# A four-block network on one core: routed slots summed by TensorE early in the next step, placing moved behind the statistics, one 512-column bias product

**Profiler page.** One profiled execution on the slowest core, in us unless ns is written; L12 is line 12 of the kernel. 1 busy time (PEld: TensorE's weight loads), 2 busy tenths in 40 slices (PEclk: granted clock), 3 DMA queues, 4 the chain that ended last, 5 costly groups with the idle time before them and its releaser, 6 DMA issues.

```text
span 1037.6 us, 24800 instructions
## 1 busy us (share of the span) xinstructions
PE 925.7 (89%) x7911; PEld 654.4 (63%) x7911; DVE 725.1 (70%) x2128; ACT 654.9 (63%) x1433; POOL 513.8 (50%) x808
## 2 busy tenths in 40 slices
PE   2699999999999999978899888896798999999992
PEld 0244444444444444447777777774688999999991
DVE  6789888888898888625479888988853333343444
ACT  2178888888888888863578788784443444444440
POOL 5566666666665553000003665554677555555552
PEclk9889999999999999996999999987899999999997
DMA  7322223322222322006111222211455544566875
GB/s 206 95 64 65 68 66 89 84 70 71 64 66 65 106 66 64 3 4 212 52 42 63 83 80 68 70 60 32 138 168 180 168 152 154 172 212 203 275 231 167
DMA packets 91244, 111.51 MB, mean 107 GB/s; under 512 B 13524, under 2 KB 68426, under 8 KB 91120
## 3 DMA queue, kind: packets, MB, share of 16 engines
q1 hardware_dynamic: 81760, 91.82, 29.4%
q0 software_dynamic: 8640, 16.93, 4.9%
q10 hardware_dynamic: 720, 1.18, 0.4%
HBM read 29.65 MB, written 23.09 MB: 51 GB/s over the span
## 4 chain that ended last, share of the span: by engine, by line
PE 31%; DVE 17%; issue 3%; SPq 2%; DMA 2%; ACT 1%; POOL 0%; DVEq 0%; POOLq 0%; ACTq 0%
PE mix_bpt L1977 10%; PE mix_bph L1967 5%; PE mix_bpvg L1967 5%; DVE mix_stat L1402 2%; DVE mix_ST L1457 2%; PE mix_bpt L1959 1%; PE mix_bpo L1826 1%; PE mix_bpvg L1845 1%; PE mix_bpvg L1846 1%; PE mix_bph L1813 1%; DVE X L1474 1%; PE mix_bpm L1896 1%; PE mix_bpo L1828 1%; DVE mix_MM L1470 1%; DVE X L1463 1%
## 5 line engine op out<-in xcount | busy, mean ns | idle before, releaser
L599 DVE TENSOR_REDUCE attn_NM<-attn_smax 128x2 f32<-128x512 f32 x512 | 325.6, 683 | 45.5 <-PE attn_smax L729 43.2
L524 ACT ACTIVATE attn_PR<-attn_score 128x512 f32<-128x512 f32 x512 | 278.3, 599 | 58.9 <-PE attn_score L745 55.9
L1173 POOL DMA_INDIRECT sorted_rows<-mix_ZX,mix_SI x128 | 126.3, 987 | 177.2 <-issue 125.0
L1181 POOL DMA_INDIRECT results<-mix_YS,mix_IT x142 | 141.4, 996 | 112.2 <-DVE mix_IT L1712 73.3
L729 PE MATMUL attn_smax<-attn_KP,attn_QP 64*128 64x256 bf16 x1024 | 170.9, 279 | 16.5 <-DMA attn_KP<-attn_edge 13.9
L745 PE MATMUL attn_score<-attn_QP,attn_KP 64*128 64x256 bf16 x1024 | 165.4, 273 | 11.6 <-DVE attn_NM L599 8.8
L1326 ACT ACTIVATE mix_W<-mix_bph,L 128x256 f32<-128x256 f32 x142 | 59.9, 473 | 146.0 <-PE mix_bph L1967 146.0
L745 PEld LDWEIGHTS attn_score<-attn_QP,attn_KP 64*128 64x128 bf16 x1024 | 70.8, 94 | 114.8 <-ACT attn_PR L524 81.3
L1977 PEld LDWEIGHTS mix_bpt<-attn_W2T,mix_W 128*128 128x128 f32 x1136 | 137.8, 192 | 4.5 <-issue 0.9
L777 PE MATMUL attn_pv<-attn_PR,attn_V 128*32 128x256 f32 x2048 | 136.8, 385 | 2.6 <-ACT attn_PVS L532 2.0
L1977 PE MATMUL mix_bpt<-attn_W2T,mix_W 128*128 x1136 | 138.5, 275 | 0.8 <-DVE mix_YB L1719 0.8
(11 more groups left out here) (316 smaller groups left out, 1583.3 us busy)
## 6 DMA issues: line engine op xcount, KB each, us to landing
L<-attn_WX SPq DMA_DIRECT2D x71, 322.0 KB, 2.9
attn_QP<-attn_S SPq DMA_DIRECT2D x96, 128.0 KB
attn_KP<-attn_S SPq DMA_DIRECT2D x93, 128.0 KB
W2raw<-sorted_rows SPq DMA_DIRECT2D x71, 130.0 KB, 2.1
mix_W<-L SPq DMA_DIRECT2D x32, 257.0 KB
attn_w_raw<-results SPq DMA_DIRECT2D x13, 512.0 KB, 4.8
attn_w_raw<-in_L_ffn_w SPq DMA_DIRECT2D x16, 256.0 KB, 6.0
out<-X SPq DMA_DIRECT2D x7, 512.0 KB, 4.0
```

Of the source, the lines that this page charges most:

```text
L524: nc.scalar.activation(PR[:, n % PRB, :], SC[n % SCB][:, :], ACT.Exp).then_inc(exp_out, 1)
L599: nc.vector.tensor_reduce(NM[:, k % NMB, :, h ^ 1], PM[n % SCB][:, :].rearrange("p (t m) -> p t m", t=TPB), AX.X, ALU.max, negate=True).th ...
L1173: nc.gpsimd.indirect_dma_start(out=sorted_rows, out_offset=bass.IndirectOffsetOnAxis(ap=SI[:, g % ZBUFS, n, i:i + 1], axis=0), in_=ZX[:, g ...
L1181: nc.gpsimd.indirect_dma_start(out=results, out_offset=bass.IndirectOffsetOnAxis(ap=IT[:, j % OUTS, n:n + 1], axis=0), in_=YS[:, j % OUTS, ...
```

**Timings so far.**

| what | us |
|---|---|
| median of 3 runs | 1040.19 (1039.39 to 1040.78) |
| the profiled execution's own time | 1039.36 |
| its span | 1037.6 |
| PE busy in the span | 925.7 (89%) |
| DVE busy | 725.1 (70%) |
| ACT busy | 654.9 (63%) |
| POOL busy | 513.8 (50%) |
| stretch 600 to 640, inside the mixing steps: DVE busy | 35.82 of 40 |
| same stretch: PE, ACT, POOL busy | 34.93, 31.67, 22.90 of 40 |
| same stretch: granted PE clock | 1.00 |

**Task.**

```python
x = x + attention(layernorm(x))            # 16 heads
x = x + ffn(layernorm(x))                  # per batch row one of 8 experts, with a bias b2; hidden_states + 0.3 * out
x = x + rwkv(layernorm(x))                 # linear recurrence over the tokens, values and gates
x = x + routed(layernorm(x))               # per token the best 2 of 8 experts:
    logits = _ln(xf) @ router_w.T + router_b
    topw, topi = jax.lax.top_k(softmax(logits), 2)
    out = sum over the 2 of  gate * (gelu(_ln(xf) @ W1.T + B1) @ W2.T + B2)
```

**Change tried.** The running slot heads are one row `head` (8 numbers, one per expert) instead of a scanned array. `ranks` leaves complete slots in PSUM: the triangular product, three products with ones that add the totals of earlier tiles, and a one-row product that adds the head; four more products and a one-row product give the next head. It is called early in the next step, behind the routed turn. `places` copies the head, multiplies the slots from PSUM by the masks, reduces and converts; it stands behind the third norm's statistics. The token numbers (`goal`) are written by an iota on POOL for each group instead of a DVE copy. The ffn bias is one product over all 512 columns, first in its bank. Dropped declarations and the changed counts of constants are cut here.

```diff
-    N_BEST, N_PLACE = 13, 6
+    N_BEST, N_PLACE = 13, 4
...
             def scatter(g, some):
 
                 if 0 in some:
+                    if g >= ZBUFS:
+                        pool.wait_ge(scattered[g % ZBUFS], scattered_by(g - ZBUFS))
+                    else:
+                        pool.wait_ge(wo_full, E * FT // TPG)
+                    nc.gpsimd.iota(ZX[:, g % ZBUFS, :, :, C].bitcast(I32), pattern=[[TOKENS, TOP], [1, TPG]], base=g * TPG,
+                                   channel_multiplier=TILES).then_inc(goals_in, 1)
                     pool.wait_ge(placed, (g + 1) * N_PLACE)
...
                 link(nc.vector.tensor_tensor(behind[:, :], top[:, 1, :], top[:, 0, :], ALU.subtract))
-                if g >= ZBUFS:
-                    dve.wait_ge(scattered[g % ZBUFS], scattered_by(g - ZBUFS))
-                nc.vector.tensor_copy(ZX[:, g % ZBUFS, :, :, C].bitcast(I32), goal[:, :, g * TPG:(g + 1) * TPG])\
-                    .then_inc(goals_in, 1)
...
             def places(g):
...
-                nc.vector.tensor_copy(D1[:, :, 0], SX[:, :, TPG]).then_inc(run_in, 1)
                 dve.wait_ge(ranks_full, g + 1)
-                link(nc.vector.tensor_copy(D1[:, :, 1:], PM[:, 96:96 + TPG * ER].rearrange("p (t e) -> p e t", t=TPG)))
-                dve.wait_ge(run_in, g + 1)
-                link(nc.vector.tensor_tensor_scan(SX[:, :, :].rearrange("p e t -> p (e t)"),
-                                                  keep[:, :, :].rearrange("p e t -> p (e t)"),
-                                                  D1[:, :, :].rearrange("p e t -> p (e t)"), 0.0, ALU.mult, ALU.add))
-                link(nc.vector.tensor_tensor(SL[:, :, :], PM[:, 64:64 + TPG * ER].rearrange("p (t e) -> p t e", t=TPG),
-                                             SX[:, :, 0:TPG].rearrange("p e t -> p t e"), ALU.add))
-                link(nc.vector.tensor_tensor(EQ2[:, :, :, :], M[:, :, :, :],
-                                             SL[:, :, :].unsqueeze(1).to_broadcast([P, TOP, TPG, ER]), ALU.mult))
+                link(nc.vector.tensor_copy(head[:, 0, :], PM[0:1, 96:96 + ER]))
+                link(nc.vector.tensor_tensor(EQ2[:, :, :, :], M[:, :, :, :], PM[:, 64:64 + TPG * ER].rearrange(
+                    "p (t e) -> p t e", t=TPG).unsqueeze(1).to_broadcast([P, TOP, TPG, ER]), ALU.mult))
                 link(nc.vector.tensor_reduce(slot[:, :, :], EQ2[:, :, :, :], AX.X, ALU.add))
+                if g >= ZBUFS:
+                    dve.wait_ge(scattered[g % ZBUFS], scattered_by(g - ZBUFS))
                 link(nc.vector.tensor_copy(SI[:, g % ZBUFS, :, :], slot[:, :, :]))
...
                 if valid(k - 2):
                     ffn_residual(k - 2)
-                if valid(k - 6):
-                    places(k - 6)
                 if valid(k - 2):
                     norm_stats(1, k - 2)
                 if valid(k - 4):
                     rwkv_residual(k - 4)
                     norm_stats(2, k - 4)
+                if valid(k - 6):
+                    places(k - 6)
                 if norms(k) and k > 0:
                     rsqrts(k)
...
                 scan(k - 3)
-                places(k - 6)
                 if valid(k - 2):
                     ffn_residual(k - 2)
                     norm_stats(1, k - 2)
                 norm_stats(2, k - 4)
+                places(k - 6)
...
             def second_product(g):
...
+                nc.tensor.matmul(PO[:, :].rearrange("p (b t c) -> p b t c", b=BPG, t=TPB), ones[0:1, :],
+                                 BR[0:1, g % 2, :, :].unsqueeze(2).to_broadcast([1, BPG, TPB, C]), start=True, stop=False)
                 for n in range(TPG):
                     b, i = divmod(n, TPB)
                     pe.wait_ge(g_out, (g * BPG + b + 1) * FT)
                     for f in range(FT):
-                        nc.tensor.matmul(PO[:, tile_cols(n)], G[:, b, f, i * P:(i + 1) * P],
-                                              W0[:, g % 2, b, F + f * C:F + (f + 1) * C], start=(f == 0), stop=False)
-                    mm = nc.tensor.matmul(PO[:, tile_cols(n)], ones[0:1, :], BR[0:1, g % 2, b, :], start=False, stop=True)
+                        mm = nc.tensor.matmul(PO[:, tile_cols(n)], G[:, b, f, i * P:(i + 1) * P],
+                                              W0[:, g % 2, b, F + f * C:F + (f + 1) * C], start=False, stop=(n == TPG - 1 and f == FT - 1))
...
-                    if n == 1 and valid(g - 2) and with_ranks:
-                        ranks(g - 2)
...
             def ranks(g):
 
                 pe.wait_ge(masked, g + 1)
                 if g > 0:
                     pe.wait_ge(placed, g * N_PLACE)
-                m12 = M12[:, :, :].rearrange("p t e -> p (t e)")
-                nc.tensor.matmul(PM[:, 64:64 + TPG * ER], trib[:, :], m12, start=True, stop=True)
-                nc.tensor.matmul(PM[:, 96:96 + TPG * ER], onesb[:, :], m12, start=True, stop=True).then_inc(ranks_full, 1)
+
+                for t in range(TPG):
+                    out = PM[:, 64 + t * ER:64 + TPG * ER]
+                    rhs = M12[:, 0:TPG - t, :].rearrange("p t e -> p (t e)")
+                    nc.tensor.matmul(out, (onesb if t > 0 else trib)[:, :], rhs, start=(t == 0), stop=False)
+                nc.tensor.matmul(PM[:, 64:64 + TPG * ER].rearrange("p (t e) -> p t e", t=TPG), ones[0:1, :],
+                                 head[:, :, :].to_broadcast([1, TPG, ER]), start=False, stop=True)
+                for t in range(TPG):
+                    nc.tensor.matmul(PM[:, 96:96 + ER], onesb[:, :], M12[:, t, :], start=(t == 0), stop=False)
+                nc.tensor.matmul(PM[:, 96:96 + ER], ones[0:1, :], head[:, 0, :], start=False, stop=True).then_inc(ranks_full, 1)
...
                 if valid(k - 5):
                     route_turn(k - 5)
+                if valid(k - 6):
+                    ranks(k - 6)
                 if valid(k - 1):
                     first_product(k - 1)
...
                     turn_lists(0, EARLY, PT0)
-                    ranks(k - 6)
-                values_gates(k - 3, False)
+                ranks(k - 6)
+                values_gates(k - 3)
```

More of the change, by code:

```diff
@@ L914, in mixers_and_experts @@
         lcol = sb("lcol", [P, 2, ER])
-        goal = sb("goal", [P, TOP, TILES], I32)
         revi, rev, starti = sb("revi", [P, ER], I32), sb("rev", [P, ER]), sb("starti", [P, ER], I32)
@@ L937, in mixers_and_experts @@
         behind, lean = sb("behind", [P, TPG]), sb("lean", [P, TPG])
-        keep = sb("keep", [P, ER, TPG + 1])
-        D1, SX = sb("D1", [P, ER, TPG + 1]), sb("SX", [P, ER, TPG + 1])
-        SL, slot = sb("SL", [P, TPG, ER]), sb("slot", [P, TOP, TPG])
+        slot, head = sb("slot", [P, TOP, TPG]), sb("head", [1, 1, ER])
         SI = sb("SI", [P, ZBUFS, TOP, TPG], U32)
@@ L986, in mixers_and_experts @@
             sem(n) for n in "yn yt_full yt_out scanned vg_full th_out gated x_rwkv".split())
-        zn, z_copied, zt_full, zt_out, lg_full, found, masked, ranks_full, run_in, placed, goals_in, leaned, shared = (
-            sem(n) for n in "zn z_copied zt_full zt_out lg_full found masked ranks_full run_in placed goals_in leaned shared".split())
+        zn, z_copied, zt_full, zt_out, lg_full, found, masked, ranks_full, placed, goals_in, leaned, shared = (
+            sem(n) for n in "zn z_copied zt_full zt_out lg_full found masked ranks_full placed goals_in leaned shared".split())
         scattered = [sem(f"scattered{n}") for n in range(ZBUFS)]
@@ L1138, in _ @@
             nc.gpsimd.iota(starti[:, :], pattern=[[CAP, ER]], base=0, channel_multiplier=0).then_inc(consts, 1)
-            nc.gpsimd.iota(goal[:, :, :], pattern=[[TOKENS, TOP], [1, TILES]], base=0,
-                           channel_multiplier=TILES).then_inc(consts, 1)
             nc.gpsimd.memset(tri[:, :], 1.0).then_inc(consts, 1)
             nc.gpsimd.memset(ones[:, :], 1.0).then_inc(consts, 1)
-            nc.gpsimd.memset(keep[:, :, :], 1.0).then_inc(consts, 1)
             nc.gpsimd.memset(one[:, :], 1.0).then_inc(consts, 1)
@@ L1154, in _ @@
             nc.gpsimd.memset(half_[:, :], 0.5).then_inc(consts, 1)
-            pool.wait_ge(consts, 16)
+            pool.wait_ge(consts, 14)
             nc.gpsimd.affine_select(out=tri[:, :], in_=tri[:, :], compare_op=ALU.is_gt, fill=0.0, base=0,
                                     pattern=[[1, P]], channel_multiplier=-1).then_inc(consts, 1)
-            nc.gpsimd.memset(keep[:, :, 0:1], 0.0).then_inc(consts, 1)
             nc.gpsimd.memset(empty[:, :, :], 0.0).then_inc(pad_set, 1)
@@ L1271, in shares @@
                         .then_inc(shared, 1)
-            act.wait_ge(consts, 18)
+            act.wait_ge(consts, 15)
             for k in range(GROUPS + 1):
@@ L1369, in _ @@
             nc.vector.tensor_scalar(rwS[:, :], PT1[:, 2 * C:2 * C + ER], rls[:, 0:1], None, ALU.mult).then_inc(mix_set, 1)
-            dve.wait_ge(consts, 18)
+            dve.wait_ge(consts, 15)
```

(13 more changed lines are left out.)

**Estimate beforehand.** DVE's list of dependent work was taken to bound the eleven steps with placing, PE the early ones. About 8 us plus 3.5 to 4 us, the last steps cancelling out, gave about 12 us: 1028.5 us, between 1023.5 and 1034.

**Outcome.** The edit saved 0.83% of the run time.

The kernel after takes 1031.69 us (median of 6 runs, 1030.84 to 1035.48), the kernel before on the same chip 1040.49 us. The ratio is 0.9917, with a 95% interval of 0.9896 to 0.9938: 8.8 us or 0.8% faster.

A forecast was written before the change was run, and what follows sets the result against it.

The forecast's parts named there:

- the steady steps: Steps k = 6 to 16, eleven with placing: each as long as DVE's list of work, about 14 us.
- the early steps: Five steps without placing, taken as PE's, 11.25 us each: the cheaper ffn bias saves 3.5 to 4 us in all.
- the larger count: PE's ten count products for two: 1 to 1.5 us more a step, expected to stay hidden in steps 6 to 16.
- the way to 1047 us: Longer count delays activations and residual over 1 us; PE limits steps 6 to 16, about 1 us more each; slower: 0.04.
- the last steps: Residual no longer waits behind the placing, perhaps 1 us gained; three counts among the expert products give that back.
- the sum of 12 us: Total forecast gain, about 12 us: about 8 us from steps with placing, 3.5 to 4 us from those before.
- the early term: Cheaper ffn bias on PE in five steps without placing: about 0.7 us each plus filling a short wait, 3.5 to 4 us.
- the steady term: Shorter placing and no token-number copy on DVE: 0.7 to 0.8 us a step, about 8 us over eleven steps.

**Why the prediction was right, and where it was not.**

The change sums routed slots on TensorE early in the next step, shortens the placing on DVE and moves it behind the third norm's statistics, and makes the ffn bias one product of 512 columns. Forecast were 1028.5 us, within 1023.5 to 1034; measured 1031.69 us against 1040.49. The main cause of the gain is DVE's shorter list in the eleven steps with placing: they took 152.51 us before and 142.70 after, 9.8 us less, 0.89 us each.

- That in the steady steps DVE goes from operation to operation, so that a step is as long as its list: right. With three DVE operations (0.77 us) put back into each placing the step grew from 13.01 to 13.74 us and the kernel took 1043.21 us, all of the gain lost. The Trainium skill ("VectorE: DVE Perf Modes", section "Rules for kernel authors") has the same advice for chained operations: "Minimize op *count*, not sems". The trace agrees on the count: each repeated 64-element product cost 0.26 us, and the operations removed were of 8 to 40 elements.
- That this saves 0.7 to 0.8 us a step, about 8 us: somewhat small. Step by step it was 0.81 to 1.11 us. The placing itself went from 1.54 to 0.88 us, and the dropped copy of token numbers gave 0.08 us, as forecast. Not counted was the place: before, the first operation on the last statistics came 1.00 us after these began; now the placing starts 0.79 us after they began and fills the time until they are written. That is 0.2 us a step. Of these 0.94 us a little went again, as some operations behind the placing took longer (one of 12 elements 220 ns on average instead of 179); why is open.
- That the early steps, which have no placing, are PE's and the bias saves 0.7 us in each of five, 3.5 to 4 us: this step failed. The product did get cheaper, by more than forecast; bias and ffn products together went from about 4.2 to 3.1 us. But with the new bias alone in the kernel before, the time was 1038.87 us, ratio 0.9989 (0.9974 to 1.0004): 1.6 us less, by the interval at most 2.7 us. The path was wrong. The last early step (4 to 5) has a second loop of 10.95 us, scan, values and gates, tanh, residual, statistics and scales, in which the bias does not lie; in the kernel before DVE already waited 1.61 us for the tanh in it. PE's list was only 0.3 us longer, and the rest became a wait of 1.08 us for the scan. The rows of PE showed that PE had almost no idle time; that DVE waited too, hence that a loop through both was nearly as long, had to be read from DVE's rows. From step 4 to step 5 the two traces with the old bias have 11.26 and 11.27 us and the four with the new one 10.94 to 10.95.
- The same term also carried the 11.25 us of one step over to five. In the kernel before, the five are 14.06, 18.93, 13.75, 12.26 and 11.27 us long: in the first three PE also transposes the experts' weights and waits for DVE's copies of them, and the granted clock was 0.66 to 1.00 from 470 to 530 us. What the bias was worth in these steps the runs do not show. From step 0 to 5 they have 70.3 and 72.2 us with the old bias, 71.3 to 74.8 with the new: no gain to be seen there.
- That the larger count costs PE 1 to 1.5 us and stays hidden in the steady steps: right. It cost 1.00 us at a granted clock of 1.00, and PE still waits 0.85 us for the scan. With the old bias put back into the kernel after, PE's list is 12.71 us against DVE's 13.00, and the kernel took 1032.87 us. So the way to 1047 us, PE as the limit of the steady steps, did not come about.
- That the last steps gain 1 us and lose as much: about right, but not isolated. From step 16 to the first second product of the experts it was 48.1 us before and 49.5 after. The ffn residual came earlier, as forecast (10.2 instead of 12.4 us after DVE wrote the norms' scales in step 16); the counts from there on took 1.0 to 1.5 us each where two products had taken about 0.05.

So the sum of 12 us was 3 us too high: the early term of 3.5 to 4 us was almost absent, and the steady term was 1.8 us larger. That the total still came out inside the range is in part luck, as the two errors have opposite signs.

What stays open: whether the new bias changes the granted clock in the early steps. From 500 to 510 us it was 1.00 and 0.71 in the two traces with the old bias and 0.52 to 0.67 in the four with the new one; from 520 to 530 us 0.95 and 1.00 against 0.68 to 1.00. Two traces are too few to tell this from chance, and it was not tried further. The parts of the steady gain, too, are read from rows: no run has the dropped copy or the overlap with the statistics by itself.

The move of the placing was needed for the early count. With the placing left at its old place and all else as after, DVE waited 1.8 to 4.2 us a step for the count, and the kernel took 1067.41 us.

**What to carry to other kernels.**

Where one engine runs a chain of small dependent operations without a wait, count operations: each costs about its full time, and moving sums to an engine that still waits in that step pays even if that engine does more work in all. Before counting on a saving on a busy engine, look whether another engine waits for it in turn: a busy PE beside a waiting DVE is a loop through both, and only what lies in the loop helps. And look at every step that a saving is multiplied by: the five early steps here were 11 to 19 us long. When an engine's result is asked for earlier in a step, put its reader where the result is already there; in this kernel the same operations 3 us earlier in the list cost 36 us.

**What the runs showed of the hardware.**

- A float32 product of one row and 128 columns cost 0.41 us for its two passes, more than a full product beside it (two passes, about 0.31 us). Its weight loads took 185 ns (mean in the steady steps before), those of the full products 191 ns. The Trainium skill ("TensorE: Matmul & The Clock Gate", section "LDWEIGHTS (loading the stationary operand)") says that a load's time goes by columns and not by the rows of the contraction; the trace agrees in that. Its figure for 128 columns, an estimate of 107 ns by columns over 1.2, is near the bf16 loads here (96 to 100 ns). The float32 ones took 185 to 201 ns in the same stretch and those of the transposes 141 ns, and the measurement decides.
- Sixteen full passes in a row took 1.9 us (527.99 to 529.88 in the kernel after), where four groups of four between bias products took 0.61 to 0.64 us each, 2.5 us in all. Taking the bias out of their midst gave 0.6 us that no sum had.
- The one-row product over 512 columns cost 1.05 us for two passes, a little more than four passes over 256 columns (0.97 us in an early step of the kernel before, 537.37 to 538.34).
